# Five picked tiles a step over two PSUM banks, and gathers that wait for row buffers alone, in a graph network kernel

### Which function is being tuned?

```python
def _basis(edge_attr):               # edge_attr: (E, 3), KS = 4
    v = edge_attr * (KS - 1)
    ...                              # eight corners s: weight and index of one of 64 taps
    return (basis, wi)

def _sconv(x, src, dst, basis, wi, W, R, b):
    z = jnp.einsum('nc,kco->nko', x, W)
    msg = 0
    for s in range(basis.shape[1]):
        msg = msg + basis[:, s, None] * z[src, wi[:, s]]
    agg = jax.ops.segment_sum(msg, dst, num_segments=n)
    ...
    return agg / jnp.clip(cnt, 1.0)[:, None] + x @ R + b

x = _bn(_leaky(_sconv(patch_embs, src, dst, basis, wi, W1, R1, b1)) + patch_embs, g1, be1)
x = _bn(_leaky(_sconv(x, src, dst, basis, wi, W2, R2, b2)) + x, g2, be2)
x = _bn(_sconv(x, src, dst, basis, wi, W3, R3, b3) + x, g3, be3)
```

### What was edited?

Five tiles a step are picked (7, 15, 23, 30, 31) instead of four (7, 15, 23, 31), so a step gathers 27. The products of picked tiles alternate between PSUM banks 5 and 6; to free bank 5, the outer product of the spline weights goes to SBUF and the hot slots to PSUM bank 4. In a step TensorE issues picked tiles 0 and 1 ahead of the item sums of chunk 0, and k + 1 ahead of chunk k; the fifth thus comes ahead of chunk 3, whose row buffer takes the last two. GpSimd's waits for item sums are gone. Some buffers change place.

```diff
-BEHIND = 6
-PICKS = (0,1,2,3)
-PICK = 7
+PICKS = (7, 15, 23, 30, 31)
...
-        hat = ps[:, 4, 0:12 * STEP].rearrange("p (n d k) -> p n d k", d=3, k=4)
+        near = ps[:, 4, 0:12 * STEP]
+        hat_low = ps[:, 4, 0:4 * STEP].rearrange("p (n k) -> p n k", k=4)
+        hats = off[:, 0:8 * STEP].rearrange("p (d n k) -> p d n k", d=2, k=4)
         coord = ps[:, 4, 12 * STEP:15 * STEP]
         ids_ps = ps[:, 4, 15 * STEP:15 * STEP + J]
         rows_ps = ps[:, 4, 15 * STEP + J:15 * STEP + J + WB]
-        near = ps[:, 5, 0:12 * STEP]
-        hat_outer = ps[:, 5, :].rearrange("p (n c b) -> p n c b", c=4, b=4)
...
-            def gather_sources(table, phase, par, twice, group_free, rest=STEP, picked_in=(), summed_up=None):
+            def gather_sources(table, phase, par, twice, group_free, rest=STEP, picked_in=()):
...
-                        if summed_up and r % 4 == 0 and summed_up(s // 4):
-                            pool.wait_ge(*summed_up(s // 4))
-                            pool.sem_inc(gathers_go, 1)
-                        if s >= rest or q in picked_in and r == PICK:
+                        if s >= rest or s in picked_in:
...
-                    def chunks_summed(four):
-
-                        earlier = four < BEHIND
-                        if earlier and not due(l * STEPS + i) or path.narrow and four % 2:
-                            return None
-                        ch = (four - BEHIND) % 8 * chunks // 8
-                        return s_done[ch % 4], chunks // 4 * (l * STEPS + i - earlier) + ch // 4 + 1
-
-                    gather_sources(x_rows, l + 1, par, twice, free, padded if last else STEP, path.picks, chunks_summed)
+                    gather_sources(x_rows, l + 1, par, twice, free, padded if last else STEP, path.picks)
...
+            if path.narrow:
+                hat_outer = onehot[:].rearrange("p n c -> p (n c)")[:, 0:16 * STEP].rearrange("p (n c b) -> p n c b", c=4, b=4)
+                spot = ps[:, 4, 4 * STEP:12 * STEP].rearrange("p (n s) -> p n s", s=LOCAL)
+            else:
+                hat_outer = ps[:, 5, :].rearrange("p (n c b) -> p n c b", c=4, b=4)
+                spot = onehot[:, :, 0:J]
...
-                v.tensor_tensor(onehot[:, :, 0:count], ids_ps[:, 0:count].unsqueeze(1).to_broadcast([P, STEP, count]),
-                                slots.unsqueeze(2).to_broadcast([P, STEP, count]), ALU.is_equal).then_inc(dve_step, 1)
-
-                v.tensor_scalar(coord.rearrange("p (n d) -> p d n", d=3), meta[:, par, 0:3, :], 3.0, 3.0, ALU.mult, ALU.min).then_inc(meta_used, 1)
-                dve.wait_ge(meta_used, n + 1)
+
+                v.tensor_scalar(coord.rearrange("p (d n) -> p d n", d=3), meta[:, par, 0:3, :], 3.0, 3.0, ALU.mult, ALU.min
+                                ).then_inc(dve_step, 1)
+                dve.wait_ge(dve_step, prior + 1)
                 for to in (off[:], near):
                     v.scalar_tensor_tensor(to.rearrange("p (m k) -> p m k", k=4),
                                            coord.unsqueeze(2).to_broadcast([P, 3 * STEP, 4]), 0.0,
...
                 dve.wait_ge(dve_step, prior + 3)
                 v.scalar_tensor_tensor(near, off[:], -1.0, near, ALU.mult, ALU.min).then_inc(dve_step, 1)
                 dve.wait_ge(dve_step, prior + 4)
-                v.tensor_scalar(hat.rearrange("p n d k -> p (n d k)"), near, 1.0, 0.0, ALU.add, ALU.max).then_inc(dve_step, 1)
-                v.tensor_scalar(hat_mid[:], near.rearrange("p (n d k) -> p n d k", d=3, k=4)[:, :, 1, :], 1.0, 0.0,
-                                ALU.add, ALU.max).then_inc(dve_step, 1)
-                dve.wait_ge(dve_step, prior + 6)
-                v.tensor_tensor(hat_outer, hat[:, :, 2, :].unsqueeze(3).to_broadcast([P, STEP, 4, 4]),
-                                hat_mid[:].unsqueeze(2).to_broadcast([P, STEP, 4, 4]), ALU.mult).then_inc(dve_step, 1)
+                v.tensor_scalar(off[:, 0:8 * STEP], near[:, 4 * STEP:12 * STEP], 1.0, 0.0, ALU.add, ALU.max
+                                ).then_inc(dve_step, 1)
+                v.tensor_scalar(near[:, 0:4 * STEP], near[:, 0:4 * STEP], 1.0, 0.0, ALU.add, ALU.max
+                                ).then_inc(dve_step, 1)
+                dve.wait_ge(dve_step, prior + 5)
+                v.tensor_tensor(spot, ids_ps[:, 0:count].unsqueeze(1).to_broadcast([P, STEP, count]),
+                                slots.unsqueeze(2).to_broadcast([P, STEP, count]), ALU.is_equal).then_inc(meta_used, 1)
+                v.tensor_tensor(hat_outer, hats[:, 1].unsqueeze(3).to_broadcast([P, STEP, 4, 4]),
+                                hats[:, 0].unsqueeze(2).to_broadcast([P, STEP, 4, 4]), ALU.mult).then_inc(dve_step, 1)
+                dve.wait_ge(meta_used, n + 1)
...
-                    q, last_of = (tiles * ch) // QUART, (tiles * (ch + 1)) % QUART == 0
+                    q = (tiles * ch) // QUART
 
                     if due(layer.chunks * n1 + ch - 3):
                         dve.wait_ge(s_done[ch % 4], each * n1 + ch // 4)
                     v.tensor_tensor(layer.bm[:, ch % 4], hat_outer[:, its].rearrange("p n c b -> p n (c b)").unsqueeze(3)
                                     .to_broadcast([P, tiles, 16, count]),
-                                    onehot[:, its, 0:count].unsqueeze(2).to_broadcast([P, tiles, 16, count]), ALU.mult)
+                                    spot[:, its].unsqueeze(2).to_broadcast([P, tiles, 16, count]), ALU.mult)
                     dve.wait_ge(x_in[par][q], rows_in(path, par, q, l + 1, twice))
-                    if last_of and q in path.picks:
-                        k = path.picks.index(q)
+                    for k in (k for k, s in enumerate(path.picks) if its.start <= s < its.stop):
                         dve.wait_ge(pick_done, PK * n1 + k + 1)
                         if k == 0:
                             dve.wait_ge(col_hot_ready, n1 + 1)
-                        v.tensor_tensor(picked, ps[:, 6, :].rearrange("p (j c) -> p c j", c=CH),
+                        v.tensor_tensor(picked, ps[:, 5 + (PK * par + k) % 2, :].rearrange("p (j c) -> p c j", c=CH),
                                         col_hot[:, k, :].unsqueeze(1).to_broadcast([P, CH, J]), ALU.mult
                                         ).then_inc(pick_out, 1)
                         dve.wait_ge(pick_out, 2 * PK * n1 + 2 * k + 1)
-                        v.tensor_reduce(xg[:, par, QUART * q + PICK, :], picked,
+                        v.tensor_reduce(xg[:, par, path.picks[k], :], picked,
                                         AX.X, ALU.add).then_inc(pick_out, 1)
                         dve.wait_ge(pick_out, 2 * PK * n1 + 2 * k + 2)
 
-                    v.tensor_tensor(layer.xm[:, ch % 4], hat[:, its, 0, :].unsqueeze(3).to_broadcast([P, tiles, GROUP, CH]),
+                    v.tensor_tensor(layer.xm[:, ch % 4], hat_low[:, its].unsqueeze(3).to_broadcast([P, tiles, GROUP, CH]),
                                     xg[:, par, its, :].unsqueeze(2).to_broadcast([P, tiles, GROUP, CH]),
                                     ALU.mult).then_inc(xm_ready[ch], 1)
...
-            def pick_products(l, i, k):
+            def pick_products(l, i, par, k):
 
                 n1 = l * STEPS + i
                 pe.wait_ge(row_hot_ready, PK * n1 + k + 1)
-                if due(PK * n1 + k):
-                    pe.wait_ge(pick_out, 2 * PK * n1 + 2 * k - 1)
+                if due(PK * n1 + k - 1):
+                    pe.wait_ge(pick_out, 2 * PK * n1 + 2 * k - 3)
                 if k == 0:
                     pe.wait_ge(pick_ready, l + 2)
-                padding = isinstance(i, int) and i == STEPS - 1 and QUART * path.picks[k] + PICK >= last_tiles(path)
+                padding = isinstance(i, int) and i == STEPS - 1 and path.picks[k] >= last_tiles(path)
+                bank = 5 + (PK * par + k) % 2
                 for b in range(0 if padding else WB - 1):
                     for n, x_part in enumerate((layer.x_high, x_mid, x_low)):
-                        nc.tensor.matmul(ps[:, 6, :], row_hot[:, k, b, :], x_part[:, b, :],
+                        nc.tensor.matmul(ps[:, bank, :], row_hot[:, k, b, :], x_part[:, b, :],
                                          start=(b == 0 and n == 0), stop=False)
                 for n in range(3):
-                    tr = nc.tensor.matmul(ps[:, 6, 0:TAIL * CH], row_hot[:, k, WB - 1, :], tail_part[n][:],
+                    tr = nc.tensor.matmul(ps[:, bank, 0:TAIL * CH], row_hot[:, k, WB - 1, :], tail_part[n][:],
                                           start=(padding and n == 0), stop=(n == 2))
                 tr.then_inc(pick_done, 1)
...
                         for k in range(2) if ch == 0 else range(ch + 1, min(ch + 2, PK)):
-                            pick_products(l, i, k)
+                            pick_products(l, i, par, k)
                     item_sums(l, i, ch)
```

(17 more changed lines are left out.)

### What did one profiled run look like?

One profiled execution on the slowest core, in us unless ns is written; L12 is line 12 of the kernel. 1 busy time (PEld: TensorE's weight loads), 2 busy tenths in 40 slices (PEclk: granted clock), 3 DMA queues, 4 the chain that ended last, 5 costly groups with the idle time before them and its releaser, 6 DMA issues.

```text
span 14956.4 us, 213968 instructions
## 1 busy us (share of the span) xinstructions
PE 12189.4 (81%) x71467; PEld 6966.5 (47%) x71467; DVE 11588.1 (77%) x17416; ACT 2346.5 (16%) x3225; POOL 11142.1 (74%) x11418
## 2 busy tenths in 40 slices
PE   7888888888788888888878888888887888888886
PEld 3444444444444444444444444444444444444443
DVE  7888888888877777777777777777777777777777
ACT  2222222222211111111111111111111111111111
POOL 7777777777677777777767777777776777777775
PEclk9999999999899999999989999999998999999998
DMA  2111111111111111111111111111111111111111
GB/s 48 21 22 22 21 21 22 22 21 21 33 26 25 25 26 25 26 25 25 26 33 26 25 26 25 25 26 25 26 24 35 25 26 25 25 26 25 26 25 32
DMA packets 968573, 389.23 MB, mean 26 GB/s; under 512 B 695632, under 2 KB 922221, under 8 KB 968241
## 3 DMA queue, kind: packets, MB, share of 16 engines
q0 software_dynamic: 367488, 201.16, 10.1%
q1 hardware_dynamic: 430120, 157.68, 4.4%
q10 hardware_dynamic: 170888, 29.48, 1.1%
HBM read 350.74 MB, written 36.69 MB: 26 GB/s over the span
## 4 chain that ended last, share of the span: by engine, by line
POOL 40%; issue 21%; PE 18%; DVE 13%; DMA 6%; SPq 1%; POOLq 0%; DVEq 0%; ACT 0%; ACTq 0%
POOL xg L617 40%; PE ps L1734 6%; PE ps L1718 5%; DMA xg<-x_rows,idx 4%; PE ps L1628 3%; DVE big L1337 2%; DVE big L1391 2%; DVE big L1399 2%; PE ps L1645 1%; DVE xg L1395 1%; DVE big L1180 1%; DMA big<-in_rad 1%; PE ps L1610 1%; PE ps L1748 1%; DMA xg<-in_x,idx 1%
## 5 line engine op out<-in xcount | busy, mean ns | idle before, releaser
L617 POOL DMA_INDIRECT xg<-x_rows,idx x8205 | 8047.7, 981 | 2611.3 <-issue 2350.5
L617 POOL DMA_INDIRECT xg<-in_x,idx x3125 | 3003.5, 961 | 974.9 <-issue 962.7
L1734 PE MATMUL ps<-big 128*128 128x512 bf16 x7020 | 2903.5, 414 | 992.7 <-DVE big L1391 986.9
L1718 PE MATMUL ps<-big 128*128 128x128 f32 x18816 | 2478.7, 287 | 753.4 <-DVE big L1399 749.6
L1734 PE MATMUL ps<-x_mid,big 128*128 128x512 bf16 x7020 | 2887.0, 411 | 0.0
L1734 PE MATMUL ps<-x_low,big 128*128 128x512 bf16 x7020 | 2847.4, 406 | 0.0
L1718 PEld LDWEIGHTS ps<-big 128*128 128x128 f32 x18816 | 2267.0, 197 | 895.4 <-DVE big L1399 888.7
L872 ACT COPY big<-ps 128x1024 f32<-128x1024 f32 x1176 | 1190.2, 1012 | 8913.4 <-PE ps L1718 8913.4
L1391 DVE TENSOR_TENSOR big<-ps,col_hot 128x512 f32<-128x512 f32 x1176 | 809.1, 688 | 2268.6 <-DMA xg<-x_rows,idx 1879.1
L1734 PEld LDWEIGHTS ps<-big 128*128 128x128 bf16 x7020 | 729.1, 104 | 2042.2 <-DVE big L1391 1006.7
L1628 PE MATMUL ps<-w,big 128*128 128x256 f32 x6272 | 1618.3, 404 | 67.0 <-DVE big L1180 66.8
(11 more groups left out here) (168 smaller groups left out, 9295.1 us busy)
## 6 DMA issues: line engine op xcount, KB each, us to landing
xg<-x_rows,idx POOLq DMA_INDIRECT x8205, 2.4
row_of<-pick_rows SPq DMA_DIRECT2D x294, 256.0 KB
xg<-in_x,idx POOLq DMA_INDIRECT x3125, 2.4
carry<-carry_items SPq DMA_DIRECT2D x392, 48.0 KB
agg_rows<-rts ACTq DMA_DIRECT2D x294, 64.0 KB
meta<-in_coord_t SPq DMA_DIRECT2D x294, 48.0 KB
big<-in_rad SPq DMA_DIRECT2D x196, 64.0 KB, 3.3
idx<-in_src_t SPq DMA_DIRECT2D x392, 16.0 KB
```

The lines of the kernel that those rows point to most:

```text
L617: return nc.gpsimd.indirect_dma_start(out=dst_tile, out_offset=None, in_=table, in_offset=bass.IndirectOffsetOnAxis(ap=index, axis=0))
L1718: tr = nc.tensor.matmul(ps[:, 2 * (ch % 2) + r // (tiles // 2), at:at + wide], layer.xm[:, ch % 4, r].rearrange("p a c -> p (a c)"), layer ...
L1734: nc.tensor.matmul(ps[:, 6, :], row_hot[:, k, b, :], x_part[:, b, :], start=(b == 0 and n == 0), stop=False)
```

### How fast was the old version?

| | before |
|---|---|
| time, median of 3 | 15019.2 us (15017.64 to 15024.38) |
| profiled execution: time, span | 14958.37 us, 14956.4 us |
| busy over the span: PE, DVE, POOL | 81%, 77%, 74% |
| mean granted TensorE clock, span | 0.919 |
| PE, DVE, POOL busy in 9000 to 9700 us (layer 2) | 573.7, 536.3, 533.9 us of 700 |
| granted clock in 9000 to 9700 us | 0.93 |
| `xm` product L1399 and `bm` product L1382, mean of one | 1224 ns, 1216 ns |
| reduce of a picked tile L1395, mean of one | 686 ns |
| the seven operations of the scan (L1053, L1057, L1066, L1068, L1086, L1090, L1093), sum of their means | 4.9 us |
| half of a step's tap products L1748, 16 records | 1.07 us |

### Faster or slower?

Change in run time: +0.12%.

| | before | after |
|---|---|---|
| time, median of 32 runs each | 15024.42 us | 15042.21 us |
| ratio | | 1.0012, 95% interval 1.0007 to 1.0018 |
| span of the profiled execution | 14956.4 us | 15033.7 us |
| busy over the span: PE, DVE, POOL | 81%, 77%, 74% | 86%, 81%, 73% |
| granted clock, 9000 to 9700 us | 0.93 | 0.97 |

The change made the kernel slower by about 18 us, 0.12%: outside the noise, and next to nothing beside the 280 us that the forecast gave. In a second set of runs (the experiments) the changed kernel took 15027.59 and the kernel before 14956.42 us (ratio 1.0046, 1.0029 to 1.0063), which is near the two profiles shown here (15035.55 and 14958.37 us). The sign is the same, the size small in both.

What follows compares the result with a forecast made beforehand. A TensorE and VectorE loop was to replace GpSimd as the limit: 37.2 us a step instead of 36.0, times 294, makes 350 us more; leaned a little lower for overlap to 15300 us, range 14750 to 15550.

Steps and rivals of the forecast that it cites:

- The pace before: GpSimd sets the step: 28 gathers of 0.98 us, each followed by 0.30 us, make 36.0 us; one gather less makes 34.7 us.
- the waits for item sums: GpSimd's waits cost almost nothing: 10.1 us of 700 stand behind them, 0.3 us each; removing them alone brings little.
- The loop: TensorE and VectorE, from one step's first `xm` to the next's, form a loop of 37.0 us, longer than GpSimd's 34.7 us.
- The step that failed: Sum of the TensorE and VectorE loop: 37.0 us, 37.2 with the clock, instead of 36.0; times 294, 350 us more.
- first `xm` ends to the totals' start: TensorE's totals wait for VectorE's scan, which ends 9.3 us after the first `xm`: `bm`, picked tile, `xm`, scan with gaps.
- totals to the end of the fifth picked tile: On TensorE: totals 1.0, picked tile 4.14, item sums 1.9, taps 1.0, fifth picked tile 4.14 us, reaching 21.5 us.
- VectorE's read, reduce and last `xm`: After the fifth picked tile VectorE selects, reduces and forms the last `xm`, 2.75 us.
- head of the next step to its first `xm`'s end: The next step up to its first `xm` took 11.8 us before and takes 12.8 with a fifth `row_hot`.
- The clock term: TensorE's clock is 0.93 on average, so stretches at the lower level add some tenths: 37.2 us a step after 37.0.
- The second bank: A second PSUM bank for picked tiles shortens only the wait for the first pair; no size given.
- The other side: TensorE and VectorE overlap better, GpSimd stays the limit at 34.7 us a step, 14640 us; chance of faster 0.25.

### Why was the prediction wrong in size and right in mechanism?

**What happened.** The change takes one gather of 28 from a step that GpSimd paced at about 35.9 us, and puts 21 more products on TensorE (18 of 512 columns and 3 of 64; the forecast counted 18, its 4.14 us hold them all). The fifth picked tile's products stand in a loop between TensorE and VectorE that thereby comes to 36.1 us a step. So the pace passes from one engine to a loop of two others at almost the same length, and the time hardly moves: 15042 us against 15024, a ratio of 1.0012, and 1.0046 in a second set of runs. Two runs show that this is the cause. With one more gather left out the changed kernel took 15040 us, no less than its own 15028 (the kernel before took 14956 beside both). With nothing altered but TensorE's order, the totals and taps issued behind the fifth picked tile, where TensorE stands idle anyhow, it took 14681 us, 346 us less, and its gathers followed each other without a wait.

**The pace before, and the waits for item sums.** The forecast took GpSimd to set the step by 28 gathers, and the removed waits for item sums to be worth nothing. The first was right, the second as far as 0.2%: with four picked tiles, two banks and no such waits the kernel took 0.9997 (0.9988 to 1.0007) of the time before, and with the waits put back beside five picked tiles 15048 us against 15028.

**The loop.** The forecast walked from the first `xm` (VectorE's product of spline weights and source rows, which TensorE's item sums need) of a step to the next step's: item sums, picked tile, item sums, a wait for the scan, totals, picked tile, item sums, taps, fifth picked tile, VectorE's last `xm`, head of the next step. The trace after shows that loop, link by link, and no gather in it. This was the right mechanism.

**The step that failed** is the size of that sum: 37.0 us, then 37.2 with the clock, against 36.1 measured. It was read as 1.2 us a step above GpSimd's pace, 350 us, and leaned to 280; measured are 0.2 us a step (36.1 against 35.9). The terms, from one turn in the trace after:

| term | forecast | measured |
|---|---|---|
| first `xm` ends to the totals' start (behind the scan) | 9.3 us | 8.8 us (9011.7 to 9020.5) |
| totals to the end of the fifth picked tile | 12.2 us | 12.0 us (to 9032.5) |
| VectorE's read, reduce and last `xm` | 2.75 us | 2.6 us (to 9035.1) |
| head of the next step to its first `xm`'s end | 12.8 us | 12.6 us (to 9047.7) |
| stretches at the lower clock | 0.2 us | 0 in this turn, 0.06 us in the mean of all |

The largest error is the first term, 0.5 us; the others are 0.1 to 0.2 us each, and all point the same way.

The forecast added durations and an allowance for gaps. In the trace the successor of a `bm` or `xm` product starts 0.08 us before it ends (already before the change: an `xm` product started at 9020.06, lasted 1.22 us, and the next operation started at 9021.20), and the scan takes 5.1 us from its first start to its last end, not 5.3. A part of the head's 0.2 us is the change itself, which builds the spline weights with other operations: from the last one-hot row to the first `xm` VectorE takes 6.3 us (9040.20 to 9046.49) instead of 6.6 (9043.87 to 9050.43). Starts, not durations, have to be subtracted.

The clock term failed by its place. The mean clock of a stretch was spread over the whole loop. In the turn that was read the clock is low after TensorE has waited 2.8 us for the last `xm` (0.64 in the 4.7 us behind it) and is back at 1.00 for the 12 us in which TensorE is on the chain, from the totals to the fifth picked tile. What it slows, the item sums of the last chunk (2.83 us instead of 2.03) and the taps, is done with 0.9 us to spare. Only where the low stretch is longer is that spare time used up: 33 of 285 steps took 0.5 us more, 0.06 us a step in the mean. The Trainium skill, page "TensorE: Matmul & The Clock Gate", section "Part 1: The HAM clock gate", names two levels, 1.2 and 2.4 GHz, and puts the lower one behind idle time; the trace agrees, with 0.64 behind the wait of 2.8 us.

Each error is small: 1.1 us of 37. But the forecast was a difference of two paces, 37.2 less 36.0, where 36.1 less 35.9 was true, and 294 steps made 350 us of it instead of 60. Measured are 71 us in the second set of runs and 77 us between the two profiles; in the first set, where the kernel before took 68 us more than in the second, 18 us were left. Two nearly equal limits had been found; the better centre was "no change", with both sides open, and not 280 us on one side; a chance of 0.08 for a change within 0.2% was far too small.

**The second bank.** It was said to shorten only the wait for the first pair of picked tiles. It does more: with all five tiles through one bank the kernel took 15850 us, 822 us above the changed kernel. The first pair costs 1.2 us a step there. Tile 3 then also waits for VectorE's read of tile 2, which comes behind the scan, 0.65 us. And the clock, which cost the changed kernel next to nothing, is on the chain: in about a quarter of the steps picked tile 1 falls into a stretch at 0.50, takes 6.8 us instead of 4.1, and the step 40.9 us instead of 38.1. So the change holds two terms against each other, the fifth tile's longer loop (not measured by itself) and the second bank that shortens it, and that they meet so near to GpSimd's old pace is coincidence.

**The other side** was put at 34.7 us a step and 14640 us, 380 us less than before, if GpSimd stayed the limit. The late order reached that state, with 35.0 us a step and 14681 us, where the kernel before took 14956: 275 us less. The gap is the mean of a gather, 0.98 us before and 0.993 there, 0.35 us over 27 of them. Half of all gathers take no more than 0.944 us; some beside the scan are drawn out, and that cost 28 x 0.036 = 1.0 us a step before and 27 x 0.049 = 1.3 us there. It doesn't shrink with the number of gathers.

### What carries over to other kernels?

When an engine that sets the pace is relieved, walk the next-longest loop with the starts of the trace and compare it with the new pace; if the two come within a few per cent, forecast no change and say what either side would give. Work that isn't awaited (totals, taps) belongs where its engine must wait anyway: this order alone was worth 346 us, and it is what let the gather less count at all. A mean clock is not spread over a chain: look which operations ran at the lower level, whether anybody awaited them, and by how much they can grow before somebody does. Such stretches cost 0.06 us a step in the changed kernel and 2.8 us in every fourth step with one bank.

### What did the runs show of the hardware?

A gather keeps GpSimd 0.94 us (the median of each kernel), but some beside the scan last longer. GpSimd and VectorE of the changed kernel (start us, us, operation):

```profile
9016.21 0.94 POOL L614 DMA_INDIRECT xg<-x_rows,idx  x1 [0.30 <-issue]
9017.46 1.33 POOL L614 DMA_INDIRECT xg<-x_rows,idx  x1 [0.30 <-issue]
9019.10 1.89 POOL L614 DMA_INDIRECT xg<-x_rows,idx  x1 [0.30 <-issue]
9021.30 0.94 POOL L614 DMA_INDIRECT xg<-x_rows,idx  x1 [0.31 <-issue]
```

```profile
9016.88 1.09 DVE L1058 TENSOR_TENSOR big<-big 128x896 f32<-128x896 f32 x1
9018.01 0.62 DVE L1060 TENSOR_TENSOR big<-big 128x448 f32<-128x448 f32 x1
9018.67 0.25 DVE L1078 SCALAR_TENSOR_TENSOR big<-last,carry,big 128x16 f32<-128x16 f32 x1
9018.95 1.28 DVE L1082 TENSOR_TENSOR_SCAN R<-goes,last,big 128x512 f32<-128x512 f32 x1
```

The two drawn-out gathers started while VectorE ran an operation that reads two tensors from SBUF (9017.46 within the one of 9016.88, 9019.10 within the one of 9018.95), and last 0.39 + 0.95 = 1.3 us longer together. The gather of 9016.21 had started before that operation and took 0.94 us. By the means of a gather (0.982 to 0.993 us against 0.944) this is 1.0 to 1.3 us a step in the variants that GpSimd paced, 300 to 390 us over 294 steps. No run took those operations away, so the cause is read from the coincidence alone.

The Trainium skill, page "SBUF — State Buffer", section "SBUF: two separate sides", says that a VectorE operation with two SBUF inputs and a GpSimd operation that reads SBUF share a pair of ports, which whichever starts first holds for its whole instruction while the other is blocked; that a gather is such an operation no run here shows. The trace agrees for the two gathers that started second, with 1.33 and 1.89 us instead of 0.94. It doesn't for the other order: where the gather had started first, VectorE wasn't held up. The operation of 9016.88 took its usual 1.09 us, and the product that forms `hat_outer` (L1362), which in the changed kernel also reads SBUF twice, ran at 9042.94 for its usual 0.68 us beside a gather that had started at 9042.53 and took 0.94 us.

TensorE's lower level costs what it falls on. A picked tile's 18 wide products took 4.06 us at the full level and 6.82 us in a stretch at 0.50, the item sums of a chunk 1.87 and 3.78 us, half the taps 1.00 and 1.87 us.

The kernel that GpSimd paces moved by 68 us between two sets of runs, the one that TensorE and VectorE pace by 15 us. So their ratio moved from 1.0012 to 1.0046 from one set to the other, more than either interval allows.
